# A graph layer on one core: the two layer norms at its end, rearranged from three compute engines to two

**Profiler page.** How to read it: one execution, slowest core, us unless ns; L and a number is a source line. 1 busy time by engine, 2 the same in 40 slices (tenths; PEclk the granted TensorE clock), 3 DMA queues, 4 the chain that set the end, 5 groups by cost and what they waited for, 6 DMA issues and landing times.

```text
span 1524.6 us, 37139 instructions
## 1 busy us (share of the span) xinstructions
PE 1381.8 (91%) x13612; PEld 1321.3 (87%) x13612; DVE 1140.1 (75%) x1600; ACT 1130.2 (74%) x1256; POOL 1109.9 (73%) x946
## 2 busy tenths in 40 slices
PE   6959999999999999999999999999999999999100
PEld 4749999999999999999999999999999999999100
DVE  4536777777777777777777777777777777777697
ACT  2117878888888888788888888887888888887366
POOL 1337777777777777777777777777777777775464
PEclk9979999999999999999999999999999999999655
DMA  9977777777777777777777777777777777776362
GB/s 287 348 222 214 194 196 195 196 195 196 195 195 197 196 195 196 199 195 196 196 193 199 196 196 195 197 195 196 195 196 195 193 195 193 195 197 200 100 217 113
DMA packets 125190, 303.43 MB, mean 199 GB/s; under 512 B 18924, under 2 KB 57286, under 8 KB 125045
## 3 DMA queue, kind: packets, MB, share of 16 engines
q0 software_dynamic: 76640, 227.34, 57.1%
q1 hardware_dynamic: 48229, 75.48, 16.4%
q10 hardware_dynamic: 288, 0.26, 0.2%
HBM read 274.48 MB, written 34.93 MB: 203 GB/s over the span
## 4 chain that ended last, share of the span: by engine, by line
PE 89%; DVE 6%; DMA 3%; ACT 1%; issue 0%; POOL 0%; SPq 0%; ACTq 0%; POOLq 0%; DVEq 0%
PE ps_cb L557 39%; PE ps_sb L571 15%; PE ps_hb L537 12%; PE ps_gb L546 10%; PE ps_hb L522 9%; PE ps_hb L509 4%; DVE n_bn L755 2%; DVE n_nm L783 2%; DMA node_table<-n_sum 1%; DVE n_sum L793 1%; DMA x_raw<-in_xT 1%; DMA node_sum<-win_sum,sum_idx 0%; DVE n_mv L765 0%; ACT n_sum L474 0%; DMA gat<-node_table,src_idx 0%
## 5 line engine op out<-in xcount | busy, mean ns | idle before, releaser
L817 POOL DMA_INDIRECT gat<-node_table,src_idx x832 | 912.4, 1097 | 273.9 <-issue 256.8
L557 PE MATMUL ps_cb<-w_hi,h_hi 128*128 128x256 f32 x1664 | 470.4, 283 | 1.5 <-ACT ps_cb L396 1.4
L557 PE MATMUL ps_cb<-w_hi,h_lo 128*128 128x256 f32 x1664 | 469.2, 282 | 0.0
L557 PE MATMUL ps_cb<-w_lo,h_hi 128*128 128x256 f32 x1664 | 469.1, 282 | 0.0
L693 DVE SCALAR_TENSOR_TENSOR h_lo<-ps_hb,h_hi 128x1024 fp32r<-128x1024 f32 x208 | 254.7, 1224 | 180.5 <-ACT h_hi L422 180.5
L396 ACT ACTIVATE ps_cb<-b_b 128x1024 f32<-128x1024 f32 x208 | 214.1, 1030 | 200.7 <-DVE msg L663 200.7
L663 DVE TENSOR_TENSOR msg<-ps_cb,gate 128x1024 f32<-128x1024 f32 x208 | 254.8, 1225 | 104.0 <-PE ps_cb L557 103.9
L557 PEld LDWEIGHTS ps_cb<-w_hi,h_hi 128*128 128x128 f32 x1664 | 314.5, 189 | 2.2 <-ACT ps_cb L396 1.9
L557 PEld LDWEIGHTS ps_cb<-w_lo,h_hi 128*128 128x128 f32 x1664 | 314.6, 189 | 0.0
L557 PEld LDWEIGHTS ps_cb<-w_hi,h_lo 128*128 128x128 f32 x1664 | 314.2, 189 | 0.0
L667 DVE TENSOR_TENSOR m_lo<-msg,m_hi 128x1024 fp32r<-128x1024 f32 x208 | 254.8, 1225 | 24.6 <-ACT m_hi L403 24.4
(11 more groups left out here) (73 smaller groups left out, 2026.2 us busy)
## 6 DMA issues: line engine op xcount, KB each, us to landing
ea_raw<-in_eaT SPq DMA_DIRECT2D x138, 192.0 KB
gat<-node_table,src_idx POOLq DMA_INDIRECT x832, 3.6
node_table<-n_sum SPq DMA_DIRECT2D x48, 256.0 KB, 6.8
n_x<-in_x SPq DMA_DIRECT2D x16, 384.0 KB, 4.3
n_sum<-node_sum SPq DMA_DIRECT2D x16, 384.0 KB, 3.6
out<-n_sum SPq DMA_DIRECT2D x16, 384.0 KB, 2.5
x_raw<-in_xT SPq DMA_DIRECT2D x6, 896.0 KB, 9.9
node_sum<-in_x SPq DMA_DIRECT2D x6, 896.0 KB
```

The lines of the kernel that those rows point to most:

```text
L557: mm = nc.tensor.matmul(ps_c[:, t, :], a[:, p, t // 2, c, (t % 2) * P:(t % 2 + 1) * P], b[:, c, :], start=False, stop=(t % 2 == 1 and n == ...
L817: nc.gpsimd.indirect_dma_start(gat[:, i, t, :], None, node_table, bass.IndirectOffsetOnAxis(ap=src_idx[:, col:col + 1], axis=0)).then_inc( ...
```

**Old kernel.**

| | before |
|---|---|
| median of three runs (lowest to highest) | 1527.16 us (1524.59 to 1529.95) |
| the profiled execution | 1527.02 us, span 1524.6 us |
| granted TensorE clock, mean | 0.957 |
| PE, DVE, ACT, POOL busy | 1381.8, 1140.1, 1130.2, 1109.9 us |
| last update of the node sums begins (chain) | 1422.71 us, for 3.87 us |
| first n_sum load in the chain, then first statistics | 1426.64 us, 1429.66 us |
| loads of a ScalarE table in the last 125 us | 1, 1.283 us |

**Task.**

```python
ei = jnp.concatenate([x[src], edge_attr], axis=-1)          # 106250 edges, 256 + 64
core = jnp.maximum(ei @ W1 + b1, 0.0) @ W2 + b2
gate = jax.nn.sigmoid(ei @ Wg + bg)
msg = gate * core
agg = jax.ops.segment_sum(msg, dst, num_segments=x.shape[0])  # 6250 nodes, 256 wide
out = agg + x
mu = jnp.mean(out, axis=-1, keepdims=True)
var = jnp.var(out, axis=-1, keepdims=True)
out = (out - mu) * jax.lax.rsqrt(var + EPS) * gamma + beta
y = x + out
m = jnp.mean(y, axis=-1, keepdims=True)
v = jnp.var(y, axis=-1, keepdims=True)
return (y - m) / jnp.sqrt(v + eps)
```

**Patch.** The gamma multiply moves from GpSimd to VectorE, fused with the subtraction of the mean; the factor 1/deviation is applied in the add of x, whose accumulator output gives the row sums. The second variance comes from a Square with accumulator output on ScalarE. The first normalization on ScalarE and the second set of statistics on VectorE are gone. x for the first 8 chunks is loaded earlier, for the other 9 into gather buffers of the ring as they come free near the end of the message loop (n_x_late lies over that ring). Beta is added on VectorE, for 11 chunks before the first statistics and for 6 within the pipeline. The largest lag falls from 3 to 2.

```diff
-            sp.wait_ge(gathered[TAIL - 1], (more + 1) * (64 * USES[TAIL - 1]))
+            sp.wait_ge(h_ready, (more + 1) * QUADS - 2 * RING)
             for c in range(NS):
                 load_x(c)
+            for c in range(NS, NC):
+                done = QUADS - RING + 1 + (c - NS) // 2
+                sp.wait_ge(h_ready, more * QUADS + done)
+                sp.wait_ge(g_seeded, more * QUADS + done)
+                load_x(c)
             sp.wait_ge(pass_open, more + 2)
-            skewed([(load_x_later, 0), (load_sum, 1), (store, NS)])
+            skewed([(load_sum, 1), (store, NS)])
...
+            def variance(c):
+                rows, R, _ = norm_rows(c)
+                q = c % NS
+                act.wait_ge(n_nm_done, c + 1)
+                for r in range(R):
+                    last = nc.scalar.activation(n_sq[0:rows, r, :], n_sum[0:rows, q, r, :], ACT.Square, scale=1.0 / H ** 0.5,
+                                                bias=n_nm[0:rows, q, r:r + 1], accum_out=n_var[0:rows, q, r:r + 1])
+                last.then_inc(n_var_done, 1)
...
-            skewed([(deviation(0), 0), (apply(0), 0), (deviation(1), 2), (apply(1), 3)])
+            skewed([(deviation, 0), (variance, 1), (deviation2, 1), (apply, 2)])
...
+            def center_scale(c):
...
+                dve.wait_ge(n_mv_done, c + 1)
+                for r in range(R):
+                    v = n_sum[0:rows, q, r, :]
+                    last = nc.vector.scalar_tensor_tensor(out=v, in0=v, scalar=n_mv[0:rows, q, r, 0:1], in1=gamma_b[0:rows, :],
+                                                          op0=ALU.subtract, op1=ALU.mult)
+                last.then_inc(n_scaled, 1)
             def middle(c):
...
-                dve.wait_ge(n_scaled, c + 1)
-                nc.vector.tensor_tensor(v, v, n_x[0:rows, c % NS, 0:R, :], ALU.add).then_inc(n_mid_done, 1)
+                dve.wait_ge(n_xb_done, c + 1)
+                dve.wait_ge(n_rs_done, c + 1)
+                dve.wait_ge(n_scaled, c + 1)
+                for r in range(R):
+                    v = n_sum[0:rows, q, r, :]
+                    last = nc.vector.scalar_tensor_tensor(out=v, in0=v, scalar=n_rs[0:rows, q, r:r + 1],
+                                                          in1=x_rows(c)[0:rows, r, :], op0=ALU.mult, op1=ALU.add,
+                                                          accum_out=n_tot[0:rows, q, r:r + 1])
+                last.then_inc(n_mid_done, 1)
+            def mean(c):
...
+                nc.vector.tensor_scalar(n_nm[0:rows, c % NS, 0:R], n_tot[0:rows, c % NS, 0:R], -1.0 / (H * H ** 0.5), None,
+                                        ALU.mult).then_inc(n_nm_done, 1)
...
-            skewed([(moments(0), 0), (middle, 2), (mean_var(0), 0), (inverse(1), 3), (moments(1), 2), (shift(1), 3),
-                    (mean_var(1), 2), (inverse(0), 0), (shift(0), 0)])
+            def add_beta(c):
+                rows, R, _ = norm_rows(c)
+                v = x_rows(c)[0:rows, 0:R, :]
+                dve.wait_ge(n_x_loaded[c], 16)
+                nc.vector.tensor_tensor(v, v, beta_b[0:rows, None, :].to_broadcast([rows, R, H]), ALU.add).then_inc(n_xb_done, 1)
...
+            for c in range(AHEAD):
+                add_beta(c)
+            skewed([(moments, 0), (beta_ahead, 0), (middle, 1), (mean_var, 0), (mean, 1), (inverse2, 2), (center_scale, 0), (shift, 2),
+                    (inverse, 0)])
...
-            skewed([(add_beta, 0), (scale_gamma, 1)])
```

More of the change, by code:

```diff
@@ L54 @@
 NREST = N - NCHUNKS * P * NR
+NC = NCHUNKS + 1
+AHEAD = 11
 def gnn_program(nc, xT, x, src_t, dst_t, dst, eaT, w1, b1, w2, b2, wg, bg, gamma, beta, ident_d, iota_d, out):
@@ L136, in gnn_program @@
         n_x = sb("n_x", [P, NS, NR, H])
+        n_sq = sb("n_sq", [P, NR, H])
         n_bn = sb("n_bn", [P, 2, NR, 6])
-        n_mv = sb("n_mv", [P, 2, NS, NR, 2])
+        n_mv = sb("n_mv", [P, NS, NR, 2])
         n_sd = sb("n_sd", [P, 2, NS, NR])
-        n_rs = sb("n_rs", [P, 2, NS, NR])
-        n_nm = sb("n_nm", [P, 2, NS, NR])
+        n_rs = sb("n_rs", [P, NS, NR])
+        n_tot = sb("n_tot", [P, NS, NR])
+        n_nm = sb("n_nm", [P, NS, NR])
+        n_var = sb("n_var", [P, NS, NR])
+        n_rs2 = sb("n_rs2", [P, NS, NR])
+        n_nb = sb("n_nb", [P, NS, NR])
+        with ExitStack() as late:
+            n_x_late = late.enter_context(nc.sbuf_tensor("n_x_late", [P, RING, TPQ * 2 * H], F32))
         with ExitStack() as early:
@@ L195, in gnn_program @@
         n_loaded = [sem(f"n_loaded{i}") for i in range(NS)]
-        n_x_loaded = [sem(f"n_x_loaded{i}") for i in range(NS)]
-        n_bn_done = [sem(f"n_bn_done{i}") for i in range(2)]
-        n_mv_done = [sem(f"n_mv_done{i}") for i in range(2)]
+        n_x_loaded = [sem(f"n_x_loaded{i}") for i in range(NC)]
+        n_bn_done = sem("n_bn_done")
+        n_mv_done = sem("n_mv_done")
         n_sd_done = [sem(f"n_sd_done{i}") for i in range(2)]
-        n_rs_done = [sem(f"n_rs_done{i}") for i in range(2)]
-        n_nm_done = [sem(f"n_nm_done{i}") for i in range(2)]
-        n_applied = [sem(f"n_applied{i}") for i in range(2)]
+        n_rs_done = sem("n_rs_done")
+        n_scaled = sem("n_scaled")
         n_xb_done = sem("n_xb_done")
-        n_scaled = sem("n_scaled")
         n_mid_done = sem("n_mid_done")
+        n_nm_done = sem("n_nm_done")
+        n_var_done = sem("n_var_done")
+        n_rs2_done = sem("n_rs2_done")
+        n_nb_done = sem("n_nb_done")
+        n_applied = sem("n_applied")
         n_stored = [sem(f"n_stored{i}") for i in range(NS)]
@@ L212, in gnn_program, with x_rows @@
         STATS_AT = (10, 20, 24)
-        NC = NCHUNKS + 1
+        def x_rows(c):
+            if c < NS:
+                return n_x[:, c]
+            i, half = (TAIL + (c - NS) // 2) % RING, (c - NS) % 2
+            return n_x_late[:, i, half * NR * H:(half + 1) * NR * H].rearrange("p (r h) -> p r h", h=H)
         def skewed(steps):
@@ L330, in load_x @@
             def load_x(c):
[L331 to L335, removed]
+                rows, R, at = norm_rows(c)
+                sp.dma_start(x_rows(c)[0:rows, 0:R, :], x[at, :].rearrange("(p r) f -> p r f", r=R)).then_inc(n_x_loaded[c], 16)
             def load_sum(c):
@@ L342, in load_sum @@
                 sp.dma_start(n_sum[0:rows, q, 0:R, :], node_sum[at, :].rearrange("(p r) f -> p r f", r=R)).then_inc(n_loaded[q], 16)
-            def load_x_later(c):
-                if c >= NS:
-                    load_x(c)
             def store(c):
                 q, (rows, R, at) = c % NS, norm_rows(c)
-                sp.wait_ge(n_applied[1], c + 1)
+                sp.wait_ge(n_applied, c + 1)
                 sp.dma_start(out[at, :].rearrange("(p r) f -> p r f", r=R), n_sum[0:rows, q, 0:R, :]).then_inc(n_stored[q], 16)
-            sp.wait_ge(gathered[TAIL - 1], (more + 1) * (64 * USES[TAIL - 1]))
+            sp.wait_ge(h_ready, (more + 1) * QUADS - 2 * RING)
             for c in range(NS):
                 load_x(c)
+            for c in range(NS, NC):
[3 more added lines that the diff above has]
+                load_x(c)
             sp.wait_ge(pass_open, more + 2)
-            skewed([(load_x_later, 0), (load_sum, 1), (store, NS)])
+            skewed([(load_sum, 1), (store, NS)])
             for q in range(NS):
@@ L456, in _ @@
                 copy_sum(q - 1, ps * WINS + (WINS - 1), (WINS - 1) % 2)
[L458 to L477, removed]
@@ new lines, in apply, with deviation @@
+            def apply(c):
+                rows, R, _ = norm_rows(c)
+                q = c % NS
+                act.wait_ge(n_nb_done, c + 1)
+                for r in range(R):
+                    last = nc.scalar.activation(n_sum[0:rows, q, r, :], n_sum[0:rows, q, r, :], ACT.Identity,
+                                                scale=n_rs2[0:rows, q, r:r + 1], bias=n_nb[0:rows, q, r:r + 1])
+                last.then_inc(n_applied, 1)
+            def deviation(c):
+                rows, R, _ = norm_rows(c)
+                act.wait_ge(n_mv_done, c + 1)
+                nc.scalar.activation(n_sd[0:rows, 0, c % NS, 0:R], n_mv[0:rows, c % NS, 0:R, 1], ACT.Sqrt,
+                                     bias=eps_t[0:rows, :]).then_inc(n_sd_done[0], 1)
@@ L482, in _, with deviation2 @@
+            def deviation2(c):
+                rows, R, _ = norm_rows(c)
+                act.wait_ge(n_var_done, c + 1)
+                nc.scalar.activation(n_sd[0:rows, 1, c % NS, 0:R], n_var[0:rows, c % NS, 0:R], ACT.Sqrt,
+                                     bias=eps_t[0:rows, :]).then_inc(n_sd_done[1], 1)
+            skewed([(deviation, 0), (variance, 1), (deviation2, 1), (apply, 2)])
         @block.tensor
@@ L743, in _ @@
                     msg_low(q)
[L745 to L786, removed]
+            def moments(c):
+                rows, R, _ = norm_rows(c)
+                q = c % NS
+                dve.wait_ge(n_loaded[q], 16 * (c // NS + 1))
+                for r in range(R):
```

(53 more changed lines are left out.)

**Forecast.** VectorE was taken to bound the norms, seventeen rounds of 5.29 us; shortening each to about 4.3 saves 17 us, plus about 1 us less drain, giving 1510 us, 8 in 10 between 1502 and 1519.

**Effect.** Change in run time: -1.1%.

The changed kernel takes 1510.15 us (median) against 1526.49 us of the kernel before in the same comparison: a ratio of 0.9893, 95% interval 0.9876 to 0.991, 16.3 us less. The forecast was 1510. One of the six executions of the changed kernel, 2239.26 us at a mean granted clock of 0.556 where the others have 0.963 to 0.965, is in the median but not in the ratio; the other five took 1508.27 to 1516.58 us.

A forecast was written before the change was run, and what follows sets the result against it.

The forecast's parts named there:

- VectorE sets the round: Norms after the last node sums: VectorE busy 9.93 of 10 us bounds the round; ScalarE, 3.9 us after, comes close.
- the 1.44 us shift: One of two shifts per chunk: held back by the GpSimd multiply beside it; without GpSimd about 1.2 us less per chunk.
- dropping the second set of statistics: Norm round on VectorE: three statistics, about 0.97 us together, and three aggregations, 0.3 us, go.
- The terms of the new round: VectorE per chunk: 0.97 + 0.3 + 0.98 + 1.4 + 0.6 + 0.35 = 4.6 us, about 4.3 less overlap.
- Three centre-and-scale operations: Added to VectorE in each round: about as long as one 768-wide add, 0.98 us.
- The add of x with row sums: Middle add on VectorE, split into three with accumulator outputs: 1.4 us per round, of which up to 0.4 for the outputs.
- the three squares with row sums: ScalarE, in place of three applies: 1.9 us in its sum of 3.9 us per round.
- The sum 17 x (5.29 - 4.3) = 17 us: All norm rounds: seventeen chunks, each shortened from 5.29 to about 4.3 us, save 17 us.
- The drain: End of the kernel: about 1 us less, on top of the rounds.
- the early loads of x: Moved loads overlap the message loop, which waits for matmuls, so they cost nothing.
- eleven beta adds fit the pause: Some 10 us of VectorE adds fit between the last message work and 1429.66, when VectorE waits anyway.
- The way to a slower kernel: ScalarE in the norms: two table loads of 1.28 us per chunk, round 6.5 us, about 1548 us; slower 0.04.

**Why the prediction was right.**

The main cause is that GpSimd falls silent in the norms. Before, its two operations of about 1.8 us per chunk (beta added to x, multiply by gamma) held VectorE's two small shifts, which read two tensors each, at 0.52 and 1.44 us, where they take 0.16 alone. So 1.64 of the 5.29 us of a round (the repeating work of one chunk) were waits on the engine that sets the round. Cutting GpSimd's operations of the old kernel to one column, so that gamma and beta reach only that column, all else kept, gave 1507.41 us (0.9871 of before), as much as the whole change (1510.15 us, 0.9893). Putting one GpSimd multiply per chunk back into the changed kernel, with nobody waiting for its output, gave 1536.52 us, slower than before.

Point by point:

- That VectorE sets the round, before and after, and ScalarE comes close without setting it: right. VectorE is busy 9.93 of 10 us before and all 10 after, ScalarE 9.0 to 9.3 after. When eleven beta adds of 0.86 us are moved from VectorE's pause before the first statistics into the rounds, the kernel takes 1520.28 us, 10.1 us more.
- That the 1.44 us shift is VectorE held by GpSimd, and that the hold goes with GpSimd's work: right in kind. The forecast named the gamma multiply; by the order in time that one holds the other shift (0.52 us), and the beta add holds the long one. The sum wasn't touched by this, as both operations go.
- That dropping the second set of statistics makes room: it only pays for what is added. VectorE's own work in a round, waits taken off, was 5.29 - 1.64 = 3.65 us and is 3.87 us after, 4.73 with a beta add. The change makes VectorE work more and wait less.
- The terms of the new round were mostly too high. Three centre-and-scale operations (subtract the mean, multiply by gamma) take 1.18 us, not the 0.98 of one 768-wide add; a 768-wide beta add costs 0.86 in the same chain. The add of x with row sums takes 1.21, not 1.4: the accumulator reads show as rows of 82 ns, but the operation behind one starts 0.41 us after its predecessor, and 0.39 after it without one. The four tiny operations come to 0.33 us, not 0.6 (3.87 less 0.92 for statistics, 0.23 for aggregations, 1.18 and 1.21), the beta adds to 5 x 0.86 / 16 = 0.27 a round, not 0.35. On ScalarE the three squares with row sums take 1.48 us, as the three normalizations do (1.47), not 1.9. The mean round is 65.22 / 16 = 4.08 us; 4.3 was forecast.
- The sum 17 x (5.29 - 4.3) = 17 us counted seventeen full rounds of 5.29 us. From the first statistics of the first chunk to those of the last there are sixteen, 4.96 us on average before: the first three take 11.60 us together while the pipeline fills, the last 4.22. So the rounds gave 16 x (4.96 - 4.08) = 14.1 us. This step was too large by some 3 us: 1 for the seventeenth round and 5.3 for the old rounds, less 3.6 for the new rounds, which were set too long. The drain, from the last chunk's first statistics to the end, gave 1.9 us where 1 was forecast, and in the profiled pair the first statistics happened to start 1.15 us earlier. Forecast were 17 + 1 = 18 us in all, measured 17.1 in the profiled pair and 16.3 in the medians. The mechanism was right, but that the size came so near is partly luck between these terms.
- That the early loads of x cost nothing: nothing against it shows. From 1380 to 1400 us DMA moves 383 GB/s against 187 before, and TensorE is busy all 20 us in both. The first statistics start at 1428.02 to 1432.00 us in the four profiles with the early loads, at 1429.66 and 1430.76 in the two without; a cost of a microsecond or two would not show in that scatter.
- That eleven beta adds fit the pause: right. They run from 1418.17 to 1427.81 us, and the first sums are used at 1428.51. VectorE's wait there falls from 10.4 to 0.7 us.
- The way to a slower kernel, squares and roots in different tables of ScalarE and two loads per chunk: it did not come; the end of the kernel shows one load of 1.283 us, as before.

**What to carry to other kernels.**

A tiny operation that takes nine times its usual duration, as the shift's 1.44 us here, can be a wait that is counted as busy: put its end beside the ends of the other engines' operations before adding up "work". Moving a two-input operation from VectorE to GpSimd need not free VectorE while two-input operations run there; here an add of 0.86 us cost 1.54 us of the round (5.41 - 3.87) when it ran on GpSimd. Look first for a pause of the busiest engine: eleven adds in front of the first sums were worth 9 to 10 us.

**What the runs showed of the hardware that was not expected.**

- The hold works both ways. With one GpSimd multiply per chunk put back into the changed kernel, it took 1.97 us where it began 0.16 us into a VectorE row add of 0.47 us, and 2.44 us where it began 0.16 us into a beta add of 0.94 us; the old kernel's GpSimd operations took 1.79 to 1.82 us.
- Row sums on VectorE and ScalarE are nearly free in a run of such operations: 0.41 against 0.39 us between starts on VectorE, 0.49 in both cases on ScalarE, though the accumulator reads have rows of 82 and 186 ns. Those rows overlap the operation that follows.
